# GNN with a mixture of experts: the early tiles' rows take their fetched rows on chip and are stored plainly, and the late blocks' accumulating stores wait for them

## What was changed

The 41 tiles are no longer written to `out` when their chunk is done. The first `cc` product is added to the row in `acc`, the second as before, and the four `sums` become plain stores of the finished rows, which wait only for their `cc`. The first give waits for all four of them and for the stores of tiles 41 to 44. The planner places no give ahead of the last of the four. Two bounds are kept in registers.

```diff
@@ step_give @@
-        if max(s["chain"], s["base"]) > s["now"] or clock["POOL"] > s["now"] + 2.6:
+        if clock["POOL"] > s["now"] + 2.6:
             return False
         if batches and batches[0][0] <= s["now"]:
-            b = batches.popleft()[1]
-            emit("sums", b, (("POOL", 1.3 * (SUMS[b][1] - SUMS[b][0])),), s["now"])
+            emit("sums", batches.popleft()[1], (("POOL", 2.0),), s["now"])
             s["summed"] += 1
-        elif gives and (BLOCKS[gives[0]][0] < LAST or s["late"] <= s["now"]):
+        elif gives and s["summed"] == NSUM and s["chain"] <= s["now"] and (BLOCKS[gives[0]][0] < LAST or s["late"] <= s["now"]):
             emit("give", gives.popleft(), (("POOL", 3.4),), s["now"])
             s["given"] += 1
...
@@ wait_last @@
                 if last is None:
-                    e.wait_ge(s_base, 16 * BASE_DMAS)
                     e.wait_ge(s_out, 16 * OUT_DMAS)
-                elif last[0] == "give":
-                    e.wait_ge(s_give[last[1] % 2], 32 * (last[1] // 2 + 1))
+                    for b in range(NSUM):
+                        e.wait_ge(s_sums[b], 16)
                 else:
-                    e.wait_ge(s_sums[last[1]], 16)
+                    e.wait_ge(s_give[last % 2], 32 * (last // 2 + 1))
...
+            last_row, last_node = e.to_reg(SPARE * BS - 1), e.to_reg(N - 1)
...
@@ sums @@
                     e.wait_ge(s_comb, b1)
-                    wait_last()
-                    last = ("sums", arg)
-                    e.dma_start(out=out[b0 * 128:b1 * 128, :].rearrange("(t p) c -> p t c", p=128), in_=acc[:, b0:b1, 0:256],
-                                accum_op=ALU.add).then_inc(s_sums[arg], 16)
+                    e.dma_start(out=out[b0 * 128:b1 * 128, :].rearrange("(t p) c -> p t c", p=128),
+                                in_=acc[:, b0:b1, 0:256]).then_inc(s_sums[arg], 16)
@@ nd2 on SyncE @@
-                    if full > a0:
+                    if full > a0 >= TG:
                         e.dma_start(out[a0 * 128:full * 128, :].rearrange("(t p) c -> p t c", p=128),
-                                    acc[:, a0:full, 0:256]).then_inc(s_base if a0 < TG else s_out if c < LAST else s_late, 16)
+                                    acc[:, a0:full, 0:256]).then_inc(s_out if c < LAST else s_late, 16)
@@ cc @@
-                    if t == 0:
-                        e.wait_ge(s_base, 16 * BASE_DMAS)
-                    then(e.tensor_scalar(row(t), fetched_rows(t, 0), wts[:, 0, t:t + 1], None, ALU.mult))
+                    then(e.scalar_tensor_tensor(out=row(t), in0=fetched_rows(t, 0), scalar=wts[:, 0, t:t + 1], in1=row(t),
+                                                op0=ALU.mult, op1=ALU.add))
```

More of the change, by code:

```diff
@@ L184, in plan @@
     clock = {"PE": 0.0, "DVE": 0.0, "ACT": 0.0, "POOL": 0.0}
-    s = {"now": 0.0, "bank": 0.0, "held": {}, "free": {}, "norms": -1, "nT": 0, "nW": 0, "hh": 0, "xr": 0, "placed": 0, "tabled": 0, "read": -1, "routed": -1, "loaded": 0, "asked": False, "given": 0, "base": 1e9, "late": 1e9, "summed": 0, "chain": 0.0,
+    s = {"now": 0.0, "bank": 0.0, "held": {}, "free": {}, "norms": -1, "nT": 0, "nW": 0, "hh": 0, "xr": 0, "placed": 0, "tabled": 0, "read": -1, "routed": -1, "loaded": 0, "asked": False, "given": 0, "late": 1e9, "summed": 0, "chain": 0.0,
          "pb": 0, "pe": 0, "pG": 0, "ps": 0, "pz": 0, "ph": 0, "po": 0, "pw": 0, "zl": 0, "zat": 1e9}
@@ L414, in step_job @@
                     batches.append((end, [b1 - 1 for b0, b1 in SUMS].index(arg)))
-                if kind == "nd2" and ends(arg) in (LAST - 1, LAST):
-                    s["base" if ends(arg) < LAST else "late"] = end + 4.0
+                if kind == "nd2" and ends(arg) == LAST:
+                    s["late"] = end + 4.0
                 if kind == "sent":
@@ L759, in gnn_ffn @@
         s_stat = sem("s_stat")
-        s_base = sem("s_base")
         s_out = sem("s_out")
@@ L793, in gnn_ffn @@
         XS_BEFORE = [sum(2 * (t1 - t0) for t0, t1 in CHUNKS[:c]) for c in range(len(CHUNKS) + 1)]
-        BASE_DMAS = sum(1 for c, a0, a1 in GROUPS if a0 < TG)
         OUT_DMAS = sum(1 for c, a0, a1 in GROUPS if a0 >= TG and c < LAST)
@@ L932, in pool @@
                             out=xs, out_offset=bass.IndirectOffsetOnAxis(ap=slI[:, i, CHUNKS[c][0] + j:CHUNKS[c][0] + j + 1].bitcast(u32), axis=0),
-                            in_=xrow[:, OFF[c] + j, :], in_offset=None, bounds_check=SPARE * BS - 1,
+                            in_=xrow[:, OFF[c] + j, :], in_offset=None, bounds_check=last_row,
                             oob_is_err=False).then_inc(s_sc[n_sent % NSC], 16)
@@ L960, in pool @@
                         e.wait_ge(s_late, 16 * LATE_DMAS)
-                    last = ("give", a)
+                    last = a
                     for i in range(2):
@@ L964, in pool @@
                             out=out, out_offset=bass.IndirectOffsetOnAxis(ap=toks[:, a, i:i + 1].bitcast(u32), axis=0),
-                            in_=late_rows(a)[:, i, :], in_offset=None, bounds_check=N - 1,
+                            in_=late_rows(a)[:, i, :], in_offset=None, bounds_check=last_node,
                             oob_is_err=False, compute_op=ALU.add).then_inc(s_give[a % 2], 16)
```

## The computation

```python
def reference(x, src, dst, W, b, Wr, br, ln_g, ln_b, W1, b1, W2, b2):
    # x (6250, 256), 106250 edges, 8 experts, hidden 1024
    x = x + gnn(layernorm(x), src, dst, W, b)      # gather by src, segment sum by dst, norms, relu
    return x + ffn(layernorm(x), Wr, br, ln_g, ln_b, W1, b1, W2, b2)

def ffn(xt, ...):
    probs = softmax(layernorm-ed xt @ Wr + br)
    top_p, top_idx = top_k(probs, 2)               # two experts for a row
    weights = top_p / top_p.sum(-1)
    h = gelu(einsum('end,edh->enh', xe, W1) + b1)  # xe: layer norm with each expert's gains
    y = einsum('enh,ehd->end', h, W2) + b2
    return sum over the two chosen experts of weights * y
```

## The kernel as it stood

| | us |
|---|---|
| median of three runs (1629.34 to 1634.78) | 1630.2 |
| the profiled execution | 1623.72 |
| its span | 1622.2 |
| PE busy / DVE busy / ACT busy / POOL busy in the span | 1200.1 / 998.7 / 645.9 / 1160.8 |
| result of the last late block (VectorE) starts | 1595.4 |
| from issue to landing: a give's store, least / median / most | 2.7 / 5.4 / 8.2 |
| from issue to landing: a `sums` transfer, least / median / most | 12.3 / 16.7 / 18.0 |
| GpSimd idle ahead of gives for gives / for sums | 42.2 / 24.4 |
| DMA share and rate, 1420 to 1460 | 1.03, 291 GB/s |
| DMA share and rate, 1531 to 1580 | 0.87, 247 GB/s |
| PE busy of the 49 us from 1531 to 1580 | 49.00 |

### Profiler output for the unedited kernel

How to read it: one execution, slowest core, us unless ns; L and a number is a source line. 1 busy time by engine, 2 the same in 40 slices (tenths; PEclk the granted TensorE clock), 3 DMA queues, 4 the chain that set the end, 5 groups by cost and what they waited for, 6 DMA issues and landing times.

```text
span 1622.2 us, 27247 instructions
## 1 busy us (share of the span) xinstructions
PE 1200.1 (74%) x9290; PEld 1021.4 (63%) x9290; DVE 998.7 (62%) x2601; ACT 645.9 (40%) x1254; POOL 1160.8 (72%) x1094
## 2 busy tenths in 40 slices
PE   6961666666663964699399938988989777899992
PEld 6961535445552842598388827867868566777882
DVE  8994757676665435456564664774856456656551
ACT  3964332133310500354155305534534343655661
POOL 8885777777777777777777777777777527667234
PEclk9999756566755975799799969989999899999997
DMA  8359878767766753897599649887978669999982
GB/s 254 113 185 334 295 253 273 254 222 258 244 192 208 248 149 116 271 338 238 171 295 325 193 135 346 258 270 245 302 249 271 197 214 272 280 291 283 303 228 35
DMA packets 266879, 389.70 MB, mean 240 GB/s; under 512 B 25988, under 2 KB 226214, under 8 KB 262644
## 3 DMA queue, kind: packets, MB, share of 16 engines
q1 hardware_dynamic: 200152, 239.01, 44.9%
q0 software_dynamic: 60224, 142.54, 30.2%
q10 hardware_dynamic: 6364, 6.40, 1.2%
HBM read 307.57 MB, written 82.19 MB: 240 GB/s over the span
## 4 chain that ended last, share of the span: by engine, by line
PE 34%; DMA 26%; POOL 20%; issue 9%; DVE 8%; ACT 2%; POOLq 0%; SPq 0%; DVEq 0%; ACTq 0%
DMA gt<-zt,srcI 13%; POOL gt L903 9%; PE ps L1411 9%; PE ps L1426 8%; PE ps L1293 7%; POOL xs L931 5%; DMA out<-gt,toks 4%; DMA out<-acc 3%; PE ps L1268 2%; POOL out L963 2%; PE ps L1336 2%; PE ps L1363 2%; DVE ohl L1503 2%; POOL S L950 2%; DMA zt<-zh 1%
## 5 line engine op out<-in xcount | busy, mean ns | idle before, releaser
L903 POOL DMA_INDIRECT gt<-zt,srcI x768 | 785.1, 1022 | 241.8 <-issue 167.0
L1293 PE MATMUL ps<-gt,S 128*128 128x257 f16 x1536 | 302.5, 319 | 160.4 <-DMA gt<-zt,srcI 157.8
L1411 PE MATMUL ps<-xe,w1b 128*128 128x256 f16 x2688 | 347.9, 284 | 27.0 <-DVE xe L1849 21.2
L1240 ACT ACTIVATE h<-ps,cb 128x256 f32<-128x256 f32 x448 | 227.2, 557 | 305.7 <-PE ps L1411 303.8
L1426 PE MATMUL ps<-w2b,hT 128*128 128x256 f16 x2688 | 318.0, 276 | 22.2 <-DVE gt L1881 10.1
L1293 PEld LDWEIGHTS ps<-gt,S 128*128 128x128 f16 x1536 | 190.4, 152 | 228.5 <-DMA gt<-zt,srcI 213.4
L1411 PEld LDWEIGHTS ps<-xe,w1b 128*128 128x128 f16 x2688 | 272.3, 102 | 70.8 <-DVE xe L1849 25.2
L1426 PEld LDWEIGHTS ps<-w2b,hT 128*128 128x128 f16 x2688 | 265.0, 99 | 58.4 <-issue 12.8
L1855 DVE SCALAR_TENSOR_TENSOR hT<-h,cb,hT 128x512 f16<-128x512 f32 x224 | 167.3, 750 | 199.1 <-ACT hT L1244 198.5
L1244 ACT ACTIVATE hT<-h,cb 128x512 f16<-128x512 f32 x224 | 161.7, 722 | 7.3
L1205 ACT ACTIVATE aT<-ps 128x256 f32<-128x256 f32 x98 | 37.3, 380 | 256.4 <-PE ps L1356 256.3
(11 more groups left out here) (286 smaller groups left out, 1451.1 us busy)
## 6 DMA issues: line engine op xcount, KB each, us to landing
w1b<-ws SPq DMA_DIRECT2D x56, 1024.0 KB, 6.7
w2b<-ws SPq DMA_DIRECT2D x56, 1024.0 KB, 8.2
ws<-w2b SPq DMA_DIRECT2D x16, 1024.0 KB, 5.6
xb<-xs SPq DMA_DIRECT2D x56, 260.0 KB, 8.1
gt<-zt,srcI POOLq DMA_INDIRECT x768, 5.2
ys<-yb SPq DMA_DIRECT2D x34, 256.0 KB
zg<-zf SPq DMA_DIRECT2D x8, 1028.0 KB
gt<-zg SPq DMA_DIRECT2D x8, 1028.0 KB, 10.9
```

Source lines behind the costliest of these rows:

```text
L903: e.indirect_dma_start(out=gt[:, i % NG, :], out_offset=None, in_=zt, in_offset=bass.IndirectOffsetOnAxis(ap=srcI[:, c, r:r + 1].bitcast(u ...
L1240: inst = e.activation(h32[n % NH][:, z, :], UP[n % 2][:, z * BS:(z + 1) * BS], ACT.Gelu, bias=cb[m % 3][:, 2 * q + z:2 * q + z + 1], scale ...
L1293: inst = e.matmul(PS[r % 2][:, 0:257], S[:, r % NS, :, c], gt[:, i % NG, part * 257:part * 257 + 257], start=(c == 0 and part == 0), stop= ...
L1411: inst = e.matmul(UP[n % 2][:, z * BS:(z + 1) * BS], w[:, l, kk, j * 128:(j + 1) * 128], xe[m % 2][:, k, kk, :], start=(kk == 0 and l == 0 ...
```

## Timing with the edit

Run time went up by 1.2%.

| | before | after |
|---|---|---|
| median of 10 runs each, us | 1629.77 (1624.02 to 1634.78) | 1649.47 (1639.97 to 1658.81) |
| span of the profiled execution, us | 1622.2 | 1646.9 |
| first fetch starts | 1325.19 | 1327.23 |
| last fetch starts | 1501.50 | 1447.01 |
| last `sums` transfer issued | 1512.83 | 1457.90 |

The kernel after takes 1.0125 times as long (95% interval 1.010 to 1.015), some 20 us more. The profiled execution of before lies 6 us under its median, so the two spans differ by 24.7 us. The last fetch was issued 54 us earlier, the plain stores landed in little more than half the time, 5.4 MB of stores are gone, and the kernel is slower all the same.

A forecast was written before the change was run, and what follows sets the result against it. GpSimd's chain of gives was taken as the bound: first give 1466 us, 22 gives starting the last at 1626, 10 us more, 1636 against 1622; less 3 to 5 us, growth about 9. Predicted 1638 us, range 1619 to 1651.

The forecast's parts named there:

- the tail: End of GpSimd's chain: from the start of the last give to the end of the span, forecast at 10 us.
- the row of gives sets the end: GpSimd's queue: 22 gives follow the last stored sum, ending at 1636 us against 1622.
- The start of the row: First give on GpSimd at about 1466 us: last fetch 1448, landing and summing 8 us, plain store some 10.
- The row's length: GpSimd's gives from 1466 us: 14.7 at 8.3 us to 1588, then 6.3 at 6.1, starting the last at 1626.
- The credit of 3 to 5 us: About 5 MB of early stores removed may give back 3 to 5 us earlier in the kernel.
- the forecast growth of 9 us: Whole span: expected to grow by about 9 us, with the removed stores' gain counted.
- the result of late block 11 must wait for give 3: Ring of late results: block 11 needs give 3 landed, about 1499 us against 1490 before; TensorE stalls some 9 us.
- stays hidden behind the row: TensorE's delay of some 9 us stays behind the gives' chain, as blocks come only every 10.9 us and gives catch up.
- The way to the other side: Fetches at GpSimd's pace, first give 1455 us, gives every 7 us: kernel 1620 us; faster by over 0.3%: chance 0.25.

## Looking back

### Why the direction was right and the size too small

The main cause: the change forbids any accumulating store of the late blocks (a give, two transfers for a block) before the last fetched row is summed and stored. Twenty-two gives, each waiting for the one before it, then run in one row from 1469.2 us to the end at 1646.9, where before ten of them had gone ahead of the last sum. With this hold alone put into the kernel before, it took 1673.1 us beside 1630.1, 43 us more. With the plain stores alone (the kernel before in its own order, the finished rows of the 41 tiles stored plainly and outside the chain, the late blocks' stores sent to a scratch buffer) it took 1606.3 beside 1629.3, 23 us less. The two add up to the change: +43.1 - 23.0 = 20.1, and measured were 1649.5 - 1629.8 = 19.7. Each of these differences is known to about 5 us, so that they agree to 0.4 is in part luck.

The 43 us can be read from two traces, the kernel after and the one with plain stores in the order of before. They differ in the hold, and besides in the early stores and the buffer that the gives write to. The hold puts ten more steps behind the last sum, 10 x 7.9 = 79 us. The last sum comes sooner, as no give interrupts the fetches, and the row starts 32.4 us earlier (1469.2 against 1501.6). The other eleven steps took 87.3 instead of 92.9 us, the tail 0.8 more: 79.4 - 32.4 - 5.6 + 0.8 = 42.2, the difference of the spans 1646.9 and 1604.7.

Point by point, what was forecast and what came:

- That the row of gives sets the end and no give starts before the last sum is stored: right. With only one of the two stores of each give the kernel took 1617.8 us, 32 less. With seven more slots for late results, so that block 11 waited for no give and TensorE did not stall, it took 1651.0, no less than the 1649.5 of the kernel after.
- The start of the row, forecast at 1466 us: 1469.2. The last fetch was put at 1448 and started at 1447.0; landing, summing and storing took 22 us, not 18 (some 11 us to the sum of the last rows, forecast as 8, and 11 for the plain store, forecast as 10).
- The row's length, forecast as 14.7 steps of 8.3 us and 6.3 of 6.1, in all 160 us: it was 15 of 8.7 and 6 of 6.0, in all 166.8. This is the larger of the two steps that failed. The 8.3 was the mean of six steps of before, which ranged from 5.5 to 9.9 us. What moves it shows in two traces: five steps of the kernel after, from give 3 on, took 36.5 us, as TensorE had waited for block 11 and no weight load was issued from 1492 to 1514 us; the same five took 49.4 us with the seven more slots, where TensorE did not wait.
- The tail, forecast at 10 us: 11.0.
- The credit of 3 to 5 us for 5 MB of early stores taken out: it does not show. SyncE's queue moved 5.4 MB less, and the first fetch started 2 us later (1327.2 against 1325.2). This is the other step that failed. Single executions scatter here by more than the credit: the first fetch started between 1325.2 and 1331.1 us in the four traces with the early stores, and between 1327.2 and 1333.8 in the three without. So no trace shows a gain, and a small one is not excluded. A likely reason, not tested alone: much of the stores lay where GpSimd's issuing of the edge row fetches, not the DMA engines, set the pace. From 600 to 800 us the DMA share is 0.70 before and 0.68 after, and GpSimd is busy for 152.8 of the 200 us in both; with 0.3 us ahead of each of its 155 instructions that fills the 200 us.
- Together: 3.2 for the start, 6.4 for the steps, 0.9 for the tail and some 5 for the credit (the forecast growth of 9 us takes it in full) are the 16 us between that 9 and the 24.7 of the spans. The profiled execution of before is 6 us under its median, that of after 1 us, so the medians differ by only 20, against a forecast of 8.
- That the result of late block 11 must wait for give 3 to free a slot of the ring: right in kind, forecast with give 3 landed at 1499 and a stall of 9 us; it landed at 1505.4 and VectorE waited 12.7. That it stays hidden behind the row: right, as seven more slots ended the stall and brought the last result 11 us earlier, and the kernel took 1651.0 us.
- The way to the other side, with the first give at 1455 us and steps of 7 us: the fetches did run near GpSimd's pace (the 82 fetches, eight scatters and three plain stores among them took 119.8 us, 1.3 us each), but the last rows were landed and summed only 11 us after their fetch, the plain store took another 11, and steps took 7.9 us on average. The quarter of the traffic that this way wanted gone did not go: the ten gives that left the stretch are 2.6 MB, and from 1400 to 1450 us the DMA share was 1.03 after and 1.05 before.

That the chain must be kept at all is a matter of order between stores that may add to the same row. The Trainium skill, DMA: Bandwidth & Descriptors, section "Two DMAs through the same engine are not ordered", says that only a completed semaphore orders two transfers and that sharing a queue does not; no run here issued gives without their waits.

### What to carry to other kernels

A cheaper transfer is worth its price only if it doesn't buy an order constraint: here four plain stores freed 23 us, and the wait that they need, of a serial chain on all of them, cost 43. Before such a wait is added, count the links of the chain that will stand behind it, multiply by the step measured under the load that runs there, and compare with what the chain had already done by then. Where a view names as releaser an engine whose result the waiting instruction had long had, look for the other wait that ended in the same microsecond, and test it by removing the suspected stall.

### What the runs showed of the hardware

- The step of a chain of dependent scattered stores grew with what else the DMA engines carried. With the same two stores of 128 rows it was 8.7 us in the kernel after while weights of TensorE's blocks were loading, and 6.0 us afterwards. By stretch: 7.3 us at 171 GB/s (1499.8 to 1536.3), 9.1 us at 232 GB/s (to 1599.8), 6.0 us at 30 GB/s (to 1635.9), and 9.9 us at 249 GB/s in the kernel with seven more slots for late results (1503.1 to 1552.5). The Trainium skill, DMA: Bandwidth & Descriptors, section "Issuing engines are not separate DMA queues", says that transfers started by SyncE and by GpSimd interleave on the same 16 engines; the trace agrees, as the weights come through SyncE's queue and the gives through GpSimd's.
- Accumulating and plain store of the same rows, both issued by GpSimd: a median of 16.7 us from issue to landing, and 1.87 us of GpSimd for the issue, against 9.5 us and 1.02 us. With the plain stores in the order of before, gives among the fetches as there, it was 10.4 us and 1.03 us.
- Gives planned close behind their blocks cost a kernel with plain, unchained stores 20 us against the same stores in the order of before (1626.7 and 1606.3): an in-order queue that waits for a result with fetches behind it, and an in-order engine that needs those fetches for its next result, make a ring that turns once a block.
- A stall of TensorE gave part of its time to the stores. Without the wait of 12.7 us for give 3 the last result came 11 us sooner and the end did not (1651.0 and 1649.5 us), as five gives that took 36.5 us beside the stall took 49.4 us beside weight loads.
